# The message bias and the operand of the transposes in a graph network's end stage

## Chip, cores and metric

The kernel runs on one core of one Trainium2 chip. The metric is the device time of one execution in microseconds (us), shown as the median of several runs. The engines are named as in the profile: PE is TensorE (PEld its weight loads), DVE is VectorE, ACT is ScalarE, POOL is GpSimd, SP is SyncE.

## What is computed

A graph of 6250 nodes with 256 channels and 106250 edges goes through two layers, each closed by a residual and a layer norm. The first adds two weighted neighbour means. The second is a relational layer with Clifford linear maps:

```python
x = _layernorm(x + _L0_gnn_ref(x, edge_weight, edge_index), axis=-1)
...
m = clifford_linear(h_src * r_uv, msg_w, msg_b)
m = m * gate[:, :, None]
...
m = m * norm[:, None, None]
h_agg = jax.ops.segment_sum(m, dst, num_segments=num_nodes)
h_out = clifford_linear(h_hc + h_agg, upd_w, upd_b)
x = _layernorm(x + h_out, axis=-1)
```

Both linear maps act on 256 channels, so they can be folded into one 256x256 matrix applied after the sum over a node's edges. With S the sum over a node's edges of gated, scaled source rows times relation rows, and s the sum of the gates with the same weights, the last line per node becomes: layer norm of (nodes + dst_scale * (S @ both + s * msg_bias)). Here `nodes` already holds the first layer's result with the update map and its bias applied, `both` is the folded matrix and `msg_bias` the message bias passed through the update matrix.

## The kernel before, in words

The nodes lie in NB = 49 blocks of 128, a block's 256 channels along the free dimension of one tile. The long part of the program gathers rows by edge, multiplies and adds them: forward and backward passes for the first layer, then `edges1` (L1376 to L1393 on DVE, L1750 on PE, the gathers of L624 on POOL) for the second, 880 tiles of 128 edges. Its sums go to `acc1`, which holds for each block W1 = 258 columns: S in the first 256 and s in column 256.

The end stage follows when the last sum is in `acc1` (semaphore `acc1_added`). It handles the 49 blocks in BATCHES = 7 batches of BN = 7. Each engine has its own program, written out in order; semaphores tie them:

- ACT `stage(b)` (L912) copies the 256 columns of S from `acc1` into one of two `staged` buffers. It runs two blocks ahead.
- PE `turn(b)` (L1782) waits for the staged block and for the copy of the turned block before it, and transposes two 128x128 halves into the one PSUM bank `turned_bank`.
- ACT `copy_turned(b)` (L916) copies them to one of two `turned` buffers in SBUF.
- PE (L1794) multiplies the turned block by `both_t` into `linear_bank[b % 7]`, four f32 matmul records per block. Its order is turn(b+1), then the product of block b. It waits until the reader of block b - 7 has freed the bank.
- DVE `residual1(g)` has two operations per block: L1447 makes `agg_part` = s * msg_bias + the bank, L1450 makes `y1` = dst_scale * agg_part + nodes. Each is a SCALAR_TENSOR_TENSOR over 128x256.
- After seven blocks DVE `mean_and_var` runs seven BATCH_NORM_STATS2 (L1293), seven aggregates (L1298) and one addition of epsilon (L1301).
- ACT `root(g)` (L920) takes the square root of the batch's variances. It stands in ACT's order behind `copy_turned` of block 2 of the batch after, so ACT can't copy block 3 of a batch before DVE has finished the statistics of the batch before.
- DVE `coefficients1(g)` (L1435, L1437) runs after block 4 of the next batch, and ACT `normalise1(g, j)` (L928) writes batch g's output rows two batches later, one block at a time between its copies. SP stores each finished batch (L508).
- The last batch is normalised by DVE itself (L1469, L1473) and stored by L515 and L516.

POOL has nothing to do in this stage: its program ends with the last gather (L624). Early in the program it runs a few elementwise operations: L552 multiplies the relation rows by the gate weights, read with a stride of four elements, and L577 subtracts a bf16 part from an f32 tile.

## Time and profile before

| what | us |
|---|---|
| median of 3 runs | 3653.79 |
| lowest and highest of them | 3652.78, 3658.51 |
| the profiled execution's own time | 3660.8 |
| its span in the trace | 3658.8 |
| the end stage in it, from the last sum in `acc1` to the last instruction | about 3572.8 to 3652.8 |
| the last store landing | 3658.8 |

PE was busy for 2887.3 us of the span (79%), DVE 2637.3 (72%), POOL 2580.5 (71%), ACT 1468.0 (40%), and the mean granted TensorE clock was 0.977 of full speed. These shares are means over stages with different limits; nearly all of the span lies in the edge passes ahead of the end stage. The end stage is the last 2.3% of it, and it alone is touched by the change. Times in the rows below are us from the start of the span.

### The profile page before, as it was taken

The page shows a single profiled execution, that of the slowest core. Times are in us where ns is not written, and L with a number is a line of the kernel's source. Part 1 is how long each engine was busy: PE and PEld are TensorE (multiplying, and loading weights), DVE is VectorE, ACT ScalarE, POOL GpSimd, SP SyncE. Part 2 cuts the span into 40 slices and gives each one's busy share as a digit, 9 for nine tenths or more (in the row PEclk, how much of TensorE's full clock was granted, in tenths as well). Part 3 has the DMA queues.
Part 4 walks back from the last instruction along what each step waited for, and adds up shares of the span by engine and source line. Part 5 has one row for each costly group of instructions (what it writes and reads, how often), then busy time and mean ns, then how long its engine had stood idle before and what let it go on. Part 6 is the DMA issues. An engine that isn't in the chain of part 4 may idle for free.

```text
span 3658.8 us, 96904 instructions
## 1 busy us (share of the span) xinstructions
PE 2887.3 (79%) x22380; PEld 2324.8 (64%) x22381; DVE 2637.3 (72%) x9272; ACT 1468.0 (40%) x5424; POOL 2580.5 (71%) x2666
## 2 busy tenths in 40 slices
PE   7988899989988677777777777558788877777776
PEld 4888788878877566666666666435555554444445
DVE  7666666666666566666666666788888878787788
ACT  3665566656656444444444444421111111111105
POOL 2777777777777777777777777447777777777770
PEclk8999999999999899999999999879999999999999
DMA  5333333333322344444444444346556556565552
GB/s 140 109 106 106 102 106 106 106 103 106 106 101 100 121 144 143 141 144 141 142 144 142 142 144 140 114 152 181 174 174 181 173 174 178 173 182 174 173 179 72
DMA packets 375748, 506.44 MB, mean 138 GB/s; under 512 B 186608, under 2 KB 234296, under 8 KB 375596
## 3 DMA queue, kind: packets, MB, share of 16 engines
q0 software_dynamic: 98736, 234.36, 22.8%
q1 hardware_dynamic: 207465, 178.27, 16.8%
q10 hardware_dynamic: 69520, 93.50, 7.2%
q8 instruction: 10, 0.16, 0.0%
q14 instruction: 17, 0.14, 0.0%
HBM read 345.52 MB, written 160.33 MB: 138 GB/s over the span
## 4 chain that ended last, share of the span: by engine, by line
issue 24%; DMA 19%; POOL 19%; SPq 17%; DVE 14%; PE 3%; DVEq 2%; ACT 1%; POOLq 0%; ACTq 0%
POOL ring L605 17%; DMA ring<-scaled_nodes,gather_idx 13%; SPq L464 10%; SPq L415 6%; DMA records<-edge_records 5%; DVE product L1379 4%; DVE acc L1393 2%; POOL rows_by_source L590 2%; DVE ring L1367 1%; DVE product L1384 1%; SPq L451 1%; DVE onehot_w L1360 1%; DMA rows_by_source<-ring,scatter_idx 1%; DVEq L415 1%; DVE stats L1293 1%
## 5 line engine op out<-in xcount | busy, mean ns | idle before, releaser
L624 POOL DMA_INDIRECT ring<-scaled_nodes,gather_idx x880 | 858.1, 975 | 370.9 <-issue 361.1
L590 POOL DMA_INDIRECT rows_by_source<-ring,scatter_idx x880 | 870.2, 989 | 296.9 <-issue 184.8
L1575 PE MATMUL bank<-rel_parts,acc 125*128 125x258 bf16 x7920 | 963.3, 274 | 125.4 <-DVE acc L1146 123.7
L605 POOL DMA_INDIRECT ring<-in_x_dram,gather_idx x880 | 839.0, 953 | 285.3 <-issue 285.0
L1575 PEld LDWEIGHTS bank<-rel_parts,acc 125*128 125x128 bf16 x7920 | 757.2, 98 | 272.4 <-DVE acc L1146 165.0
L1750 PE MATMUL bank<-product,onehot_w 128*128 128x257 f32 x1760 | 503.6, 409 | 178.5 <-DVE product L1379 174.1
L1750 PEld LDWEIGHTS bank<-product,onehot_w 128*128 128x128 f32 x1760 | 292.2, 194 | 296.8 <-issue 201.5
L1717 PE MATMUL bank<-rel_parts,ring 125*128 125x257 bf16 x2640 | 379.4, 280 | 91.8 <-DVE ring L1367 91.8
L1230 DVE TENSOR_TENSOR acc<-acc,bank 128x129 f32 x880 | 255.0, 290 | 244.6 <-PE bank L1638 156.9
L876 ACT CAST gather_idx<-records 128x4 int32 (+1 forms) x220 | 43.3, 197 | 957.3 <-DMA ring<-scaled_nodes,gather_idx 957.3
L1393 DVE TENSOR_TENSOR acc<-acc,bank 128x257 f32 x880 | 367.9, 418 | 71.6 <-PE bank L1750 14.0
L1717 PEld LDWEIGHTS bank<-rel_parts,ring 125*128 125x128 bf16 x2640 | 245.7, 100 | 226.5 <-DVE ring L1367 163.1
L797 ACT ACTIVATE ring<-ring,weight 128x128 f32<-128x128 f32 x880 | 281.3, 390 | 254.5 <-DMA ring<-in_x_dram,gather_idx 239.3
L1146 DVE TENSOR_SCALAR acc<-types_early,iota_type 125x256 bf16<-125x256 bf16 (+1 forms) x1760 | 366.8, 295 | 7.3 <-ACT types_early L695 4.2
L702 ACT COPY product<-bank 128x258 f32<-128x258 f32 x660 | 225.4, 376 | 328.1 <-PE bank L1575 311.8
L1379 DVE TENSOR_TENSOR product<-ring 128x257 f32<-128x257 f32 x660 | 243.7, 424 | 140.8 <-DMA ring<-scaled_nodes,gather_idx 128.5
L1647 PE MATMUL bank<-ring,product 128*128 128x129 f32 x2200 | 298.8, 283 | 0.0
L1129 DVE SCALAR_TENSOR_TENSOR ring<-records,valid 128x4 f32<-128x4 f32 x220 | 37.5, 170 | 327.7 <-DMA rows_by_source<-ring,scatter_idx 327.7
L727 ACT ACTIVATE ring<-bank,weight 128x128 f32<-128x128 f32 x880 | 252.0, 371 | 52.8 <-issue 31.7
L1638 PE MATMUL bank<-ring,onehot_w 128*128 128x129 f32 x1760 | 245.1, 282 | 26.0 <-ACT ring L797 25.3
L1647 PEld LDWEIGHTS bank<-ring,product 128*128 128x128 f32 x2200 | 263.2, 191 | 3.6
L1584 PE MATMUL bank<-nodes,onehot_w 128*128 x1760 | 252.7, 287 | 0.0
(223 smaller groups left out, 3982.4 us busy)
## 6 DMA issues: line engine op xcount, KB each, us to landing
ring<-early_relation_rows SPq DMA_DIRECT2D x220, 387.0 KB
ring<-rows_by_source SPq DMA_DIRECT2D x220, 325.0 KB
early_relation_rows<-product ACTq DMA_DIRECT2D x220, 258.0 KB
early_relation_rows<-product ACTq DMA_DIRECT2D x220, 129.0 KB
records<-edge_records SPq DMA_DIRECT2D x880, 2.0 KB
rows_by_source<-ring,scatter_idx POOLq DMA_INDIRECT x880
ring<-in_x_dram,gather_idx POOLq DMA_INDIRECT x880
ring<-scaled_nodes,gather_idx POOLq DMA_INDIRECT x880
```

Of the source, the lines that this page charges most:

```text
L464: sp.dma_start(records[:, ds(i * (8 * UNROLL) + 4 * (q * UNROLL + s), 4)], rec_dram[ds(offsets[s], P), :]).then_inc(rec_in, 16)
L590: pool.indirect_dma_start(row_dram, bass.IndirectOffsetOnAxis(ap=scatter_idx[m][:, s:s + 1], axis=0), out_rows[m][:, s * W0:(s + 1) * W0], ...
L605: pool.indirect_dma_start(xg[q][:, s * H:(s + 1) * H], None, x_halves, bass.IndirectOffsetOnAxis(ap=gather_idx[q][:, s:s + 1], axis=0)).th ...
L624: pool.indirect_dma_start(hg[q][:, s * W1:(s + 1) * W1], None, h_dram, bass.IndirectOffsetOnAxis(ap=gather_idx[q][:, s:s + 1], axis=0)).th ...
L797: scaled = act.mul(xs[q][:, s * W0:s * W0 + H], xg[q][:, s * H:(s + 1) * H], weight[q][:, s:s + 1])
L1146: eq = dve.tensor_scalar(early_onehot[q][:, k * num * P:(k + 1) * num * P], types_early[0:RT, 0:num * P], iota_type[0:RT, k:k + 1], None, ...
L1379: dve.tensor_tensor(product[q][:, here], hg[q][:, here], rg[q][:, here], ALU.mult).then_inc(tile_product_ready, 1)
L1393: dve.tensor_tensor(here, here, bank[s % SUM_BANKS][:, 0:C + 1], ALU.add).then_inc(acc1_added, 1)
L1575: mm = pe.matmul(banks[t][:, 0:W1], early_onehot[q][:, c0:c0 + P], rel_part[part][:, k * W1:(k + 1) * W1], start=(part == 0 and k == 0), s ...
L1647: mm = pe.matmul(run_bank[q], run_onehot[q][:, j * P:(j + 1) * P], run_rows[q][:, j * W0:j * W0 + H + 1], start=(j == 0), stop=(j == RUN - 1))
L1717: mm = pe.matmul(row_bank[q][t][:, 0:C + 1], type_onehot[q][:, c0:c0 + P], rel_part[part][:, k * W1:k * W1 + C + 1], start=(part == 0 and ...
L1750: pe.matmul(bank[s % SUM_BANKS][:, 0:C + 1], onehot_w[q][:, s * P:(s + 1) * P], product[q][:, s * W1:s * W1 + C + 1], start=True, stop=Tru ...
```

## The change

`stage` goes: PE transposes straight out of `acc1`. The two DVE operations per block become one, y1 = dst_scale * bank + nodes. For that, POOL adds the bias part to `nodes` ahead of it: it first makes `bias_scale` = s * dst_scale for all 49 blocks (one operation over 128x49, in place of the dead `deg_src`), then adds to each block of `nodes` the term msg_bias * bias_scale[b]. The terms of blocks 0 to 13 are made by ACT, each right behind its copy of the turned block; those of blocks 14 to 48 by POOL itself, one block ahead of the addition. Eight term buffers lie where `staged` and `agg_part` were. DVE waits per block for PE and for POOL's addition, and its operation is what frees the linear bank (`linear_read`).

```diff
--- before.py
+++ after.py
@@ -254,8 +254,9 @@
         update_bank = bank[5]
         x1_turned_sb, x1_staged = w_nat[:, 0:C], w_nat[:, C:2 * C]
         assert 2 * BN * C <= 4 * UNROLL * W1 and 2 * BN * C + T <= NBX * W0
-        staged = [product[q][:, 0:C] for q in range(2)]
-        agg_part = [product[q][:, C:2 * C] for q in range(2)]
+        bias_scale = deg_src
+        TERMS, BY_ACT = 8, 2 * BN
+        bias_term = [product[k // 4][:, (k % 4) * C:(k % 4 + 1) * C] for k in range(TERMS)]
 
 
         wait_holder = sem("wait_holder")
@@ -389,12 +390,14 @@
         product_ready = sem("product_ready")
         summed1 = sem("summed1")
         acc1_added = sem("acc1_added")
-        staged_ready = sem("staged_ready")
+        bias_scale_ready = sem("bias_scale_ready")
+        act_term_ready = sem("act_term_ready")
+        pool_term_ready = sem("pool_term_ready")
+        bias_added = sem("bias_added")
         turned_done = sem("turned_done")
         turned_copied = sem("turned_copied")
         linear_done = sem("linear_done")
-        agg_ready = sem("agg_ready")
-        y1_ready = sem("y1_ready")
+        linear_read = sem("linear_read")
         stats1_ready = sem("stats1_ready")
         var1_ready = sem("var1_ready")
         eps1_added = sem("eps1_added")
@@ -624,6 +627,34 @@
                         pool.indirect_dma_start(hg[q][:, s * W1:(s + 1) * W1], None, h_dram,
                                                 bass.IndirectOffsetOnAxis(ap=gather_idx[q][:, s:s + 1], axis=0)
                                                 ).then_inc(rows_gathered[q], 16)
+
+
+            pool.wait_ge(fold_ready, 4)
+            pool.wait_ge(dst_scale_ready, 2)
+            pool.wait_ge(nodes_ready, NB)
+            pool.wait_ge(acc1_added, UNROLL * (G + 1))
+            pool.tensor_tensor(bias_scale[:, :], acc1[:, 0:NB * W1].rearrange("p (b w) -> p b w", w=W1)[:, :, C], dst_scale[:, :],
+                               ALU.mult).then_inc(bias_scale_ready, 1)
+            pool.wait_ge(bias_scale_ready, 1)
+
+            def term_product(b):
+                if b >= TERMS:
+                    pool.wait_ge(bias_added, b - TERMS + 1)
+                pool.tensor_tensor(bias_term[b % TERMS], msg_bias[:, :], bias_scale[:, b:b + 1].broadcast_to([P, C]),
+                                   ALU.mult).then_inc(pool_term_ready, 1)
+
+            def add_term(b):
+                if b < BY_ACT:
+                    pool.wait_ge(act_term_ready, b + 1)
+                else:
+                    pool.wait_ge(pool_term_ready, b - BY_ACT + 1)
+                here = nodes[:, b * C:(b + 1) * C]
+                pool.tensor_tensor(here, here, bias_term[b % TERMS], ALU.add).then_inc(bias_added, 1)
+
+            for b in range(NB):
+                if BY_ACT <= b + 1 < NB:
+                    term_product(b + 1)
+                add_term(b)
 
 
         @block.scalar
@@ -907,9 +938,10 @@
             copy_types(1, G, False)
 
 
-            def stage(b):
-
-                act.copy(staged[b % 2], acc1[:, b * W1:b * W1 + C]).then_inc(staged_ready, 1)
+            def term(b):
+                if b >= TERMS:
+                    act.wait_ge(bias_added, b - TERMS + 1)
+                act.mul(bias_term[b % TERMS], msg_bias[:, :], bias_scale[:, b:b + 1]).then_inc(act_term_ready, 1)
 
             def copy_turned(b):
                 act.wait_ge(turned_done, b + 1)
@@ -930,15 +962,13 @@
                 if j == BN - 1:
                     y.then_inc(out_built, 1)
 
-            act.wait_ge(acc1_added, UNROLL * (G + 1))
-            stage(0)
-            stage(1)
+            act.wait_ge(bias_scale_ready, 1)
             for g in range(BATCHES):
                 for j in range(BN):
                     b = g * BN + j
                     copy_turned(b)
-                    if b + 2 < NB:
-                        stage(b + 2)
+                    if b < BY_ACT:
+                        term(b)
                     if g >= 2:
                         normalise1(g - 2, j)
                     if g and j == ROOT_AT:
@@ -1442,18 +1472,14 @@
                     dve.wait_ge(out_built, g - 2)
                 for j in range(BN):
                     b = g * BN + j
-                    p = b % 2
                     dve.wait_ge(linear_done, b + 1)
-                    dve.scalar_tensor_tensor(out=agg_part[p], in0=msg_bias[:, :], scalar=acc1[:, b * W1 + C:b * W1 + C + 1],
-                                             in1=linear_bank[j][:, 0:C], op0=ALU.mult, op1=ALU.add).then_inc(agg_ready, 1)
-                    dve.wait_ge(agg_ready, b + (BN + 1))
-                    y = dve.scalar_tensor_tensor(out=y1[g % 3][:, j * C:(j + 1) * C], in0=agg_part[p],
-                                                 scalar=dst_scale[:, b:b + 1], in1=nodes[:, b * C:(b + 1) * C],
-                                                 op0=ALU.mult, op1=ALU.add)
+                    dve.wait_ge(bias_added, b + 1)
+                    dve.scalar_tensor_tensor(out=y1[g % 3][:, j * C:(j + 1) * C], in0=linear_bank[j][:, 0:C],
+                                             scalar=dst_scale[:, b:b + 1], in1=nodes[:, b * C:(b + 1) * C],
+                                             op0=ALU.mult, op1=ALU.add).then_inc(linear_read, 1)
                     if g and j == COEFFICIENTS_AT:
                         coefficients1(g - 1)
-                y.then_inc(y1_ready, 1)
-                dve.wait_ge(y1_ready, g + 1)
+                dve.wait_ge(linear_read, (g + 2) * BN)
                 if g >= 2:
                     dve.wait_ge(out_built, g - 1)
                 mean_and_var(y1[g % 3], g % 2, g + 1, under_root[g % 2][:, 0:BN], stats1_ready, var1_ready, eps1_added)
@@ -1461,7 +1487,7 @@
             dve.wait_ge(rel_rows_ready, PAIRS * sum(BY_PE))
             dve.wait_ge(dst_scale_ready, 2)
             dve.wait_ge(nodes_ready, NB)
-            dve.sem_inc(agg_ready, BN)
+            dve.sem_inc(linear_read, BN)
             for g in range(BATCHES):
                 residual1(g)
             last, q = BATCHES - 1, (BATCHES - 1) % 2
@@ -1775,11 +1801,10 @@
 
 
             def turn(b):
-                pe.wait_ge(staged_ready, b + 1)
                 if b:
                     pe.wait_ge(turned_copied, b)
                 for k in range(2):
-                    mm = pe.transpose(turned_bank[:, k * P:(k + 1) * P], staged[b % 2][:, k * P:(k + 1) * P], ident[:, :])
+                    mm = pe.transpose(turned_bank[:, k * P:(k + 1) * P], acc1[:, b * W1 + k * P:b * W1 + (k + 1) * P], ident[:, :])
                 mm.then_inc(turned_done, 1)
 
             pe.wait_ge(acc1_added, UNROLL * (G + 1))
@@ -1789,7 +1814,7 @@
                 if b + 1 < NB:
                     turn(b + 1)
                 pe.wait_ge(turned_copied, b + 1)
-                pe.wait_ge(agg_ready, b + 1)
+                pe.wait_ge(linear_read, b + 1)
                 for k in range(2):
                     mm = pe.matmul(linear_bank[b % BN][:, 0:C], turned[b % 2][:, k * P:(k + 1) * P],
                                    both_t[:, k * C:(k + 1) * C], start=(k == 0), stop=(k == 1))
```

## Rows read from the trace of the kernel before

**Rows 1.** The chain that ended last in the end stage: start us, us, what

```profile
3583.83 0.49 DVE product L1447
...
3594.91 2.39 DVE stats L1293 x7
...
3598.22 0.39 DVE product L1447
3598.64 0.48 DVE acc L1450
...
3604.43 0.50 DVE acc L1450
3604.95 2.40 DVE stats L1293 x7
...
3646.19 2.39 DVE stats L1293 x7
```

**Rows 2.** Busy time by stretch, PE, PEld, DVE, ACT, POOL, then PEclk, DMA, GB/s

```profile
3572.80:3577.00 4.20, 3.06 (x11) 2.41 (x12) 0.25 (x2) 2.07 (x6) 0.00 (x0) 0.68 0.02 4
...
3594.90:3604.95 10.05, 7.79 (x43) 6.31 (x43) 9.54 (x31) 7.66 (x23) 0.00 (x0) 1.00 0.12 39
...
3615.00:3626.10 11.10, 8.83 (x41) 7.16 (x40) 9.75 (x31) 7.58 (x22) 0.00 (x0) 0.85 0.21 71
```

**Rows 3.** Who waited for whom in the end stage: total, times, longest, us

```profile
ACT roots L920 <- DVE under_root L1301: 15.4, 7, 2.4
```

**Rows 4.** Timeline of the stage's start: start us, us, what [idle before]

```profile
3572.39 0.42 DVE L1393 TENSOR_TENSOR acc<-acc,bank 128x257 f32 x1 [0.33 <-PE bank L1750]
...
3573.39 0.41 PE L1782 MATMUL bank<-ident,product 128*128 128x128 f32 x2 [1.14 <-ACT product L912]
3573.84 0.37 ACT L916 COPY onehot_w<-bank 128x256 f32<-128x256 f32 x1 [0.28 <-PE bank L1782]
```

**Rows 5.** Timeline around the root of the first batch

```profile
3588.01 0.17 DVE L1301 TENSOR_SCALAR under_root<-mean_var 128x7 f32<-128x7 f32 x1
...
3588.22 0.21 ACT L920 ACTIVATE roots<-under_root 128x7 f32<-128x7 f32 x1 [2.41 <-DVE under_root L1301]
3588.33 0.35 ACT L916 COPY onehot_w<-bank 128x256 f32<-128x256 f32 x1
...
3588.83 0.41 PE L1782 MATMUL bank<-ident,product 128*128 128x128 f32 x2 [1.78 <-ACT onehot_w L916]
...
3589.07 1.03 PE L1794 MATMUL bank<-both_t,onehot_w 128*128 128x256 f32 x4
...
3592.33 1.03 PE L1794 MATMUL bank<-both_t,onehot_w 128*128 128x256 f32 x4
```

**Rows 6.** Groups of the end stage: busy us, mean ns of one, idle before

```profile
L928 ACT ACTIVATE acc<-ring,shift,rroots 128x256 f32<-128x256 f32 x28 | 17.0, 608 | 0.0
```

**Rows 7.** POOL's groups of the whole run: busy us, mean ns, idle before

```profile
L577 POOL TENSOR_TENSOR product<-product,rel_parts 125x1032 f32<-125x1032 f32 x2 | 4.3, 2138 | 5.0 <-ACT rel_parts L660 3.9 <-ACT rel_parts L668 1.2
L552 POOL TENSOR_TENSOR product<-product,ring 125x256 f32<-125x256 f32 x4 | 4.1, 1057 | 12.6 <-DMA gate_bb<-in_L_gnn_gate_b_dram 12.6
...
L537 POOL MEMSET pad_rec<- 128x1 f32 x1 | 0.1, 102 | 0.0
```

**Rows 8.** Timeline, DVE beside a running POOL operation, 40 to 47 us

```profile
40.01 1.24 DVE L1038 SCALAR_TENSOR_TENSOR acc<-acc,bank 1x440 f32<-1x440 f32 x2 [1.14 <-PE bank L1508]
...
40.80 2.14 POOL L577 TENSOR_TENSOR product<-product,rel_parts 125x1032 f32<-125x1032 f32 x1 [3.85 <-ACT rel_parts L660]
...
41.28 2.13 DVE L1040 TENSOR_SCALAR acc<-acc 1x880 int32<-1x880 f32 x1
...
45.87 0.83 DVE L1077 TENSOR_SCALAR acc<-tile_base 1x880 int32<-1x880 f32 x1 [2.46 <-issue]
```

**Rows 9.** One line of DVE, all its instructions: ns min/median/max, starts

```profile
L988 DVE TENSOR_SCALAR acc<-acc x98: 360/374/1029, 8.6 to 59.3; 125x850 bf16<-125x850 bf16 x98
```

**Rows 10.** Timeline of the tail: the first store of the last batch

```profile
3652.39 0.32 SPq L515 DMA_DIRECT2D out_dram<-acc  x1
```

## The prediction

> **What bounds the end stage now.** I read the chain that ended last first. From the end of the first batch it stays on DVE: seven statistics, seven aggregates, the epsilon, then two SCALAR_TENSOR_TENSOR per block, again and again [rows 1]. One batch is 3604.95 - 3594.91 = 10.04 us. One block's pair takes about 0.91 us, of which L1447 to L1450 is 3598.64 - 3598.22 = 0.42. The table by stretch says the same: DVE is busy for 9.54 of 10.05 us, PE for 7.79 and ACT for 7.66 [rows 2]. So DVE's count of operations sets the pace, and POOL is empty. The second thing to see is a hand-over that DVE's slowness hides: ACT stands 15.4 us in all at the square root, up to 2.4 us at a time, until the statistics are done [rows 3], and while it stands there PE gets no turned block.
>
> **What the removed operation opens, and what is late next.** Take L1447 away and DVE's own work per batch is 10.04 - 7 x 0.42, about 7.1 us. PE needs one block each (3592.33 - 3589.07) / 3 = 1.09 us [rows 5], 7.6 us per batch at the full clock. Neither is the new period, because ACT's root ties them into a ring. Its length, piece by piece:
> - Statistics to the end of the epsilon: 3594.91 to 3598.22 [rows 1], 3.31 us.
> - Epsilon's end (3588.01 + 0.17 = 3588.18) to root, copy of block 3, transposes of block 4 and the product of block 3, which starts at 3589.07 [rows 5]: 0.89 us.
> - Products of blocks 3 to 6 of the batch: 3589.07 to 3592.33 + 1.03 = 3593.36 [rows 5], 4.29 us.
> - Hand-over to DVE, 0.04 as between epsilon and root, and the last y until the statistics start, 3604.95 - 3604.43 = 0.52 [rows 1, 5]: 0.56 us.
>
> The sum is 9.05 us. Blocks 0 to 2 of a batch are made by PE during the statistics, so they don't add to it. In the ring PE idles some 1.4 us per batch. The gain per batch is therefore 1.0 us and not the 2.9 that the removed operation was busy.
>
> **Start.** Today the last sum ends at 3572.81, the staging copy has to come first, and the first copy of turned data starts at 3573.84 [rows 4]. Without staging, PE can start its transposes some 0.14 after the sum, as it does behind ACT's copy [rows 5], at 3572.95, and need the same 0.45 until ACT's copy: 3573.40, 0.44 us earlier. ACT also waits for POOL's bias_scale. That is one strided operation of 49 elements. At the dearest rate of an element that POOL shows, L552's (1.057 - 0.10) / 256 = 3.7 ns [rows 7], it is 0.10 + 0.18 = 0.28 us, inside the 0.59 us that the first transposes take; cover gone, it would cost at most that once. The last block of the first batch saves L1447 too, 0.49 us and the gap behind it, 0.52 [rows 1]. Together 0.96 us. PE's clock is at 0.68 on average in the first 4.2 us [rows 2], its lower level (1.2 GHz) for part of it, after the edge stage's thinner last pieces; I assume that it rises with the work, not at a fixed moment.
>
> **Six periods.** From the first statistics to the last, today 3584.87 (3583.83 plus the pair's 1.04) to 3646.19 [rows 1] is 61.32 us, of which the batch at 3615 is 11.10 with the clock at 0.85 [rows 2]. New: 6 x 9.05 = 54.3, less 0.2 for the last product, which has no transposes ahead of it: 54.1. I count no fall of the clock, as PE idles for shorter stretches. Gain 7.2 us, 1.05 of which is that one slow batch and may be absent from other runs.
>
> **POOL.** Is it in time? It has no operation of this shape in the trace. L577 over 1032 elements takes 2.138 us, a one-element MEMSET 0.102 [rows 7]: 1.97 ns an element, so 0.61 us for 256. L552 over 256 takes 1.057, but it reads one operand with a stride of four elements; the new ones read contiguous rows or one repeated element. The lower bound is a few ns over nothing (hidden anyway), the upper is L552's 1.057. I take 0.61, as L577 is the nearer in its access. For blocks 0 to 13 POOL only adds, one operation per 1.09 us of PE: hidden. The ACT term is priced as L928, 0.608 [rows 6]; copy, term and addition end at 0.35 + 0.61 + 0.05 + 0.61 = 1.62 us, while the product of the same block ends 3589.07 + 1.03 - 3588.33 = 1.77 us after the copy starts [rows 5]. ACT's load falls: 14 terms come, 49 staging copies go, and no block has both a term and a normalisation. From block 14 on POOL has two operations per block, 14 per batch, 8.5 us against 9.05: hidden by 0.04 us per operation. The wait of POOL for its own products is one operation old when it comes, and queued behind it is only the next addition. If an operation costs over about 0.65 us, POOL is the bound.
>
> That sum is by the nearest row. The Trainium skill, page "GPSIMD Engine Reference", section "Performance versus the Vector engine", gives 4497 ns for a two-input f32 add of 2048 elements on GpSimd and calls it the wrong engine for elementwise work; as an estimate that is some 0.65 us for 256, right at the limit, and the sum would hardly move.
>
> **A cost that isn't in the diff.** While POOL's L577 ran (40.80 to 42.94), a DVE TENSOR_SCALAR from SBUF to SBUF took 2.13 us; the like one later, with POOL idle, 0.83. The SCALAR_TENSOR_TENSOR with one operand in PSUM, which overlapped the same POOL operation, kept its 0.6 each [rows 8]. L988, also TENSOR_SCALAR, has a median of 374 ns and a maximum of 1029, one POOL operation of L552's length [rows 9, 7]. So some DVE operations wait until a POOL operation ends. The new y reads PSUM and one SBUF tile and should go free. The epsilon, L1301, is a TENSOR_SCALAR from SBUF to SBUF and lies in the ring; with POOL back to back it waits for half an operation, 0.3 us, in five of the batches: 1.5 us. Lower end 0, upper end a whole operation each, 3 us.
>
> By the skill's "Advanced Engine Details and Errata", section "GPSIMD Details", the two engines share an interface and DVE operations in a two-port mode or with two SBUF inputs conflict. The rows above agree; by that rule L1437, two SBUF inputs, is held as well, but it stands between PE-paced blocks with 0.6 us of slack.
>
> **Sum.** -0.96 - 7.2 + 1.5 = -6.7 us. The tail behind the last statistics holds none of the touched operations: 3646.19 to the store at 3652.39, and its landing [rows 1, 10].  The profiled execution would go from 3660.8 to 3654.1. The median of the runs lies 7.0 lower; the same difference gives 3647.1.
>
> **Rivals.** (a) The ring holds, and nothing is held by POOL, or the clock goes my way: -8.2 or a little more, 3645.5. For it: the held operation is tiny. Chance 0.3, beside 0.3 for the sum as written.
> (b) POOL sets the pace mildly, 0.65 to 0.83 us per operation: dispatch between dependent operations is dearer than L577's share. Block 13's addition is done by about 3591.9; 70 operations follow, then y. At 0.75: 3591.9 + 52.5 + 0.5 = 3644.9 against 3646.19 for the last statistics, with 0.5 for small holds: about -1, 3653. Chance 0.22. At 0.77 the gain is gone: the break-even.
> (c) Slower, the place being the same pair of operations per block: at L552's pace, 1.03 us apart, the last statistics start at 3591.9 + 72.1 + 0.5 = 3664.5, +18.3: 3672. It decides from 0.88 us on (+7.3). Against: the stride. For: the only 256-element row. Chance 0.1.
> (d) The statistics too are held by POOL. Seven at 0.61 each instead of 0.34 between, and aggregates alike, add 4 us and more per batch in five batches, +20 and less the gain: about 3667. Against, and weakly: they read one tile, at 2.39 / 7 / 256 = 1.3 ns an element [rows 1], where L1077, whose like was held, takes 0.83 / 880 = 0.9 ns [rows 8], so they don't look like the same fast kind. Chance 0.08.
>
> **Numbers.** A measurement can tell from no change about 0.2%, 7.3 us. Sum and (a) together span 3643.5 to 3649.5 and lie astride of that mark (3646.5): of their 0.6, some 0.37 faster and 0.23 same. (b) gives 0.21 same and 0.01 slower, (c) and (d) 0.18 slower. That makes 0.37, 0.44, 0.19. The range from 3642.5 to 3656 holds sum, (a) and nearly all of (b), and leaves out (c) and (d).
>
> **What would show it.** In the profile after: the distance between batches of statistics 9.0 to 9.4 us (10.04 before); ACT still waits for L1301 at the root, and PE for ACT, once per batch, 1.4 us; POOL's new rows at 0.6 us each, their last addition ahead of y by more than a microsecond; DVE's L1301 between 0.17 and 0.8. If instead DVE's y waits for POOL from block 14 on, (b) or (c) is right, and POOL shows no idle time. If L1293 is longer than 0.41, (d) is. If periods are near 7.6, the ring was misread.

## The result, and the profile after

The changed kernel is slower. Its median is 3681.24 us (six runs, 3677.92 to 3683.38), that of the kernel before 3655.5 (six runs, 3652.78 to 3658.83): ratio 1.007, 95% interval 1.0058 to 1.0081, +25.7 us. In the trace the end stage, from the last sum's end to the end of the span, takes 3680.0 - 3571.49 = 108.5 us against 3658.8 - 3572.81 = 86.0 before, +22.5. Ahead of the stage, where the code is the same, the changed kernel's trace is 1.3 us shorter, so the two profiled executions are 21.2 us apart. The medians are 25.7 apart; the 3 us between that and the stage's 22.5 are in no trace here.

The chain that ended last, in the end stage of the changed kernel (start us, us, what), answers to [rows 1]:

```profile
3580.87 2.40 DVE stats L1323 x7
...
3589.86 2.40 DVE stats L1323 x7
...
3593.01 0.52 DVE under_root L1331
...
3597.13 33.45 DVE shift L1467
3630.61 0.60 ACT acc L960
...
3632.21 1.71 PE bank L1819 x4
...
3640.61 2.39 DVE stats L1323 x7
...
3649.59 2.40 DVE stats L1323 x7
...
3667.33 2.40 DVE stats L1323 x7
```

Wherever nothing is held, one batch is 3589.86 - 3580.87 = 8.99 us, against 9.05 forecast for the ring. But between the second batch and the next one in full stands a single VectorE operation of 33.45 us. It is L1467, the small negated mean (128x7) that was L1437 before. Its line, and the table by stretch (PE, PEld, DVE, ACT, POOL, PEclk, DMA, GB/s, as [rows 2]):

```profile
L1467 DVE SCALAR_TENSOR_TENSOR shift<-mean_var,rroots x6: 167/167/33443, 3587.8 to 3665.5; 128x7 f32<-128x7 f32 x6
```

```profile
3572.00:3576.00 4.00, 3.50 (x20) 3.04 (x21) 0.97 (x2) 3.12 (x8) 2.18 (x3) 1.00 0.00 0
...
3610.00:3630.00 20.00, 0.00 (x0) 0.00 (x0) 20.00 (x1) 0.00 (x0) 20.00 (x33) 0.50 0.00 0
3640.60:3649.60 9.00, 7.83 (x44) 6.47 (x43) 6.56 (x25) 6.21 (x17) 0.00 (x0) 1.00 0.32 106
```

For 20 us VectorE is in one instruction, GpSimd is never idle, and PE and ACT do nothing. PE idles, and its granted clock is 0.50, its lower level of 1.2 GHz; the four-matmul group that comes first behind the hold takes 1.71 us on the chain (0.87 elsewhere). The timeline at both ends of the hold, VectorE and GpSimd:

```profile
3596.50 0.48 DVE L1477 SCALAR_TENSOR_TENSOR acc<-bank,dst_scale,nodes 128x256 f32<-128x256 f32 x1 [0.60 <-PE bank L1819]
3596.90 0.19 DVE L1465 RECIPROCAL rroots<-roots 128x7 f32<-128x7 f32 x1
3597.13 33.44 DVE L1467 SCALAR_TENSOR_TENSOR shift<-mean_var,rroots 128x7 f32<-128x7 f32 x1
3630.49 0.86 DVE L1477 SCALAR_TENSOR_TENSOR acc<-bank,dst_scale,nodes 128x256 f32<-128x256 f32 x2
```

```profile
3587.17 0.73 POOL L652 TENSOR_TENSOR nodes<-nodes,product 128x256 f32<-128x256 f32 x1 [0.36 <-ACT product L944]
3587.85 0.61 POOL L643 TENSOR_TENSOR product<-msg_bias,deg_src 128x256 f32<-128x256 f32 x1
...
3596.66 0.60 POOL L643 TENSOR_TENSOR product<-msg_bias,deg_src 128x256 f32<-128x256 f32 x1
3597.23 0.72 POOL L652 TENSOR_TENSOR nodes<-nodes,product 128x256 f32<-128x256 f32 x1
...
3629.74 0.71 POOL L652 TENSOR_TENSOR nodes<-nodes,product 128x256 f32<-128x256 f32 x1
3630.42 0.63 POOL L643 TENSOR_TENSOR product<-msg_bias,deg_src 128x256 f32<-128x256 f32 x1
3631.01 1.41 POOL L652 TENSOR_TENSOR nodes<-nodes,product 128x256 f32<-128x256 f32 x2
```

GpSimd's pairs follow each other every 1.25 us from 3587.17 on, without a gap. A held operation should have got in at the first boundary, 3597.2. It ended only at 3630.57, some fifty boundaries later: just behind an addition that had ended at 3630.45, with the next product under way and two additions still to come. The stream went on without a pause to its end at 3632.42. From here on "stream" means GpSimd operations without a pause between them, "held" that a short operation takes longer than its 0.17 us, and "starved" that it is held for over 5 us; the longest hold short of that took 2.05. The groups of the changed stage (busy us, mean ns, idle before):

```profile
L652 POOL TENSOR_TENSOR nodes<-nodes,product 128x256 f32<-128x256 f32 x49 | 35.1, 718 | 6.5 <-ACT product L944 6.3
L1467 DVE SCALAR_TENSOR_TENSOR shift<-mean_var,rroots 128x7 f32<-128x7 f32 x6 | 34.3, 5713 | 0.2
L643 POOL TENSOR_TENSOR product<-msg_bias,deg_src 128x256 f32<-128x256 f32 x35 | 21.1, 604 | 0.0
L1323 DVE BATCH_NORM_STATS2 stats<-ring 128x6 f32<-128x256 f32 x35 | 11.9, 413 | 0.2
L944 ACT ACTIVATE product<-msg_bias,deg_src 128x256 f32<-128x256 f32 x14 | 7.2, 512 | 0.0
```

The stage adds up. To the first statistics it is 3580.87 - 3571.49 = 9.38 us (12.06 before), six periods 86.46 (61.32), the tail 12.67 (12.61): +22.5. Without the hold the six periods would be 5 x 8.99 + 8.76 = 53.7, so the hold costs 32.8 us and turns a gain of 10.3 into a loss.

### The profile page after: what moved, and what is told of

It reads as the page before. It is cut to its first block, busy times and chain, and to the rows that moved or that the text cites. A ratio compares the mean times of both kernels' runs of the same rounds, so it can differ in the third digit from the quotient of the medians.

```text
span 3680.0 us, 96906 instructions
## 1 busy us (share of the span) xinstructions
PE 2885.5 (78%) x22380; PEld 2328.8 (63%) x22381; DVE 2650.9 (72%) x9223; ACT 1459.8 (40%) x5389; POOL 2639.0 (72%) x2751
## 4 chain that ended last, share of the span: by engine, by line
issue 23%; DMA 20%; POOL 18%; SPq 16%; DVE 14%; PE 4%; DVEq 2%; ACT 1%; POOLq 0%; ACTq 0%
POOL ring L608 16%; DMA ring<-scaled_nodes,gather_idx 13%; SPq L467 9%; SPq L418 6%; DMA records<-edge_records 5%; DVE product L1409 4%; DVE acc L1423 2%; POOL rows_by_source L593 2%; DVE ring L1397 2%; DMA rows_by_source<-ring,scatter_idx 1%; SPq L454 1%; DVE onehot_w L1390 1%; DVE product L1414 1%; PE bank L1776 1%; DVE shift L1467 1%
```

## The experiments

In all of them the stage's length is compared as above (before 86.0, changed 108.5), since the body ahead of it wanders: the last sum ended between 3560.6 and 3578.1 us in the twenty traces. Each length is that of one trace. "Shift" is L1467, "epsilon" L1331, a TENSOR_SCALAR from SBUF to SBUF; lines move by one or two with an edit.

**1. One operand of the shift in PSUM.** The means are first copied to a free half of a linear bank, and the coefficients stand ahead of block 4's y.

```diff
+                dve.tensor_copy(mean_ps, pairs_of(mean_var[q], 0)).then_inc(mean_copied, 1)
...
-                dve.scalar_tensor_tensor(out=shift[q][:, :], in0=pairs_of(mean_var[q], 0), scalar=-1.0,
+                dve.wait_ge(mean_copied, g + 1)
+                dve.scalar_tensor_tensor(out=shift[q][:, :], in0=mean_ps, scalar=-1.0,
```

> The changed kernel, with one edit: the batch means are first copied to the free half of a linear bank in PSUM, and the shift reads them there, so that VectorE's shift has one SBUF tensor instead of two. It also stands ahead of block 4's y instead of behind it. Theory A (VectorE instructions with two SBUF tensors can't start while GpSimd issues back to back): no instruction of VectorE is held over 0.6 us, statistics follow each other every 9.0 to 9.2 us, the span of the end stage shrinks by some 33 us against the changed kernel, the time is about 3647 us, ratio to the kernel before about 0.998. Rival B (any short VectorE instruction from SBUF is starved once GpSimd has no gap): another one, the new copy, the reciprocal or the epsilon, shows a stall of 20 us or more, and the time stays near 3680.

Measured: 3675.48 us, ratio 1.0066 (1.0052 to 1.008). The shift takes 0.17, and the epsilon is starved in its place:

```profile
L1333 DVE TENSOR_SCALAR under_root<-mean_var x14: 170/172/30091, 2343.9 to 3661.6; 128x7 f32<-128x7 f32 x14
```

So it isn't the two SBUF inputs. **The control** has only the coefficients moved:

```diff
+                    if g and j == COEFFICIENTS_AT:
+                        coefficients1(g - 1)
                     dve.scalar_tensor_tensor(out=y1[g % 3][:, j * C:(j + 1) * C], in0=linear_bank[j][:, 0:C],
...
-                    if g and j == COEFFICIENTS_AT:
-                        coefficients1(g - 1)
```

> Control for the run above: the changed kernel with the shift only moved ahead of block 4's y, still with two SBUF tensors. Theory A: one shift is held for 30 to 34 us, time near 3680. Rival C (the stall was a coincidence of phase between the shift and GpSimd's pairs): with the moment moved by some 0.5 us the stall goes or gets much shorter, time near 3650.

Measured: 3677.49 us, one run. The same epsilon is starved, until GpSimd's last addition ends at 3627.50. Here the shift came 0.4 us earlier in its batch and was held 0.54 us only, 9.57 us into the stream but 3.21 us behind the epsilon's end, where the changed kernel's came 3597.13 - 3593.53 = 3.60 behind it. Neither of the two expectations held: the shift wasn't starved, and the time didn't fall.

```profile
3597.42 30.11 DVE L1331 TENSOR_SCALAR under_root<-mean_var 128x7 f32<-128x7 f32 x1
3626.76 0.74 POOL L652 TENSOR_TENSOR nodes<-nodes,product 128x256 f32<-128x256 f32 x1
```

**2. All terms made by ACT**, GpSimd only adds.

```diff
-        TERMS, BY_ACT = 8, 2 * BN
+        TERMS, BY_ACT = 8, NB
```

> The changed kernel with all 49 bias terms made by ScalarE, so that GpSimd has one addition per block and stands idle some 0.36 us between them. Theory A: no shift is held over 0.8 us. ScalarE then has copy, term and normalisation per block, about 0.27 + 0.42 + 0.50 = 1.19 us, above PE's 1.09, so the period of a batch is 9.3 to 9.6 us; about 3650 us, ratio 0.998 to 0.999. Rival B: a stall remains whenever GpSimd runs next to the shift, near 3660 or above.

Measured: 3644.91 us (12 runs), ratio 0.9982 (0.9974 to 0.9991), stage 76.9. No hold is over 0.37 us. The batches are 9.20 us apart. GpSimd only adds here, with gaps between the additions, and the stage is 9.1 us shorter than before.

**3. GpSimd's product as TENSOR_SCALAR.**

```diff
-                pool.tensor_tensor(bias_term[b % TERMS], msg_bias[:, :], bias_scale[:, b:b + 1].broadcast_to([P, C]),
-                                   ALU.mult).then_inc(pool_term_ready, 1)
+                pool.tensor_scalar(bias_term[b % TERMS], msg_bias[:, :], bias_scale[:, b:b + 1], None,
+                                   ALU.mult).then_inc(pool_term_ready, 1)
```

> The changed kernel with GpSimd's products written as a tensor times a per-partition scalar: one tensor operand instead of two. GpSimd still has no gap. If the repeated tensor operand of the product is what starves VectorE, no hold over 0.7 us and about 3648. If any stream without a gap does, a hold of 20 us or more stays, near 3675.

Measured: 3658.09 against 3650.37, one run each; stage 86.2. The product takes 0.92 us, dearer than the two-input form's 0.60, so a pair is 1.6 us and GpSimd sets the pace. Holds reach 1.22 us (shift) and 1.04 (epsilon), and none is starved, in a GpSimd stream of 57 us without a gap.

**4. GpSimd waits for its own last addition** ahead of each product.

```diff
-                if b >= TERMS:
-                    pool.wait_ge(bias_added, b - TERMS + 1)
+                pool.wait_ge(bias_added, b - 1)
```

> The changed kernel; GpSimd waits ahead of each of its products until its own last addition has finished, so that it runs empty once per pair. Theory F (VectorE gets in only when GpSimd has nothing queued): no hold over 1.3 us. The pair then takes about 1.35 to 1.45 us instead of 1.25, 9.5 to 10.2 us per batch of seven against the ring's 9.0, so GpSimd sets the pace from block 14 on: 3650 to 3656. Rival: the holds stay, near 3680.

Measured: 3650.18 against 3650.37, one run each; stage 78.6. Longest holds 0.52 and 0.39 us; each wait costs GpSimd some 0.1 us, and the batches stretch to 9.6 us.

**5. A busy GpSimd beside the kernel before.** Three kernels: 40 equal additions, 30 pairs as in the change, 45 products, put in the end stage; none of their results is used. The first:

```diff
+            for k in range(40):
+                if k >= 4:
+                    pool.wait_ge(busy_done, k - 3)
+                pool.tensor_tensor(w_nat[:, (k % 4) * C:(k % 4 + 1) * C], msg_bias[:, :], upd_bias[:, :], ALU.add
+                                   ).then_inc(busy_done, 1)
```

> The kernel before, with 40 additions of 128x256 f32 on GpSimd back to back from the start of the end stage, into a tile that nothing reads: 40 x 0.68 = 27 us of GpSimd, to about 3600 in the trace. Theory A: the first y (two SBUF tensors) is held for over 20 us until GpSimd has run dry, and all later ones are normal; about 22 to 25 us over the kernel before. Rival D (a VectorE instruction waits only for the GpSimd operation that is under way): every y in that stretch is longer by up to 0.7 us, none by more, some 20 of them; 5 to 14 us over the kernel before.

> The kernel before, with 30 pairs on GpSimd from the start of the end stage, as the changed kernel has them: a product with one operand repeated along the row, then an in-place addition of the product before, each with the waits that they have there; 30 x 1.25 = 38 us, nothing reads the result. Theory E (only this alternating stream starves VectorE): one VectorE instruction with two SBUF tensors, a y, a shift, or an epsilon is held for over 15 us until the stream ends; 10 to 35 us over the kernel before. Rival D (VectorE gets in when the running GpSimd operation ends, as beside the 40 equal additions): no hold over 0.7 us, 0 to 6 us over the kernel before.

> The kernel before, with 45 products on GpSimd back to back (one operand repeated along the row), 45 x 0.57 = 26 us, nothing reads them. Theory E in the form that the repeated operand is what starves: a hold over 10 us. In the form that the alternation is needed, or that two different instructions are: no hold over 0.7 us, about the time of the kernel before.

Measured, one run each: 3654.5 against 3651.52; 3673.87 and 3667.72 against 3650.37. The stages are 85.7, 94.7 and 87.5. The streams last up to 41 us, and nothing is starved. But VectorE's big y, which has both tensor operands in SBUF, is held in most cases: typically 1.01 us in the pairs and 0.90 in the products instead of 0.48, beside the additions only three times in twenty. Here VectorE asks about every microsecond while it works on blocks. The epsilon comes 3.2 us behind the last y; six epsilons did so 15 to 32 us into these streams, and none took over 0.50 us, as this one beside the pairs:

```profile
3604.65 1.02 DVE L1474 SCALAR_TENSOR_TENSOR ring<-product,dst_scale,nodes 128x256 f32<-128x256 f32 x1
...
3608.86 0.50 DVE L1325 TENSOR_SCALAR under_root<-mean_var 128x7 f32<-128x7 f32 x1
```

**6. Measuring streams behind the end of the kernel before.** VectorE signals, GpSimd runs a stream, and VectorE makes small requests in the form of shift or epsilon into it.

```diff
+            for r in range(54):
+                pool.wait_ge(go, r + 1)
...
+                    pool.tensor_tensor(here, here, slots[k % 8], ALU.add).then_inc(bench_done, 1)
```

> The kernel before, and behind its last output 54 short stretches that only measure. In each GpSimd runs without a gap, 12 pairs as the changed kernel has them, or 24 equal additions, or 12 pairs whose product takes a per-partition scalar (in turn), while VectorE asks three times, at six different phases, with an epsilon (128x7, SBUF to SBUF), a shift (128x7, two SBUF tensors) or a y of two SBUF tensors (128x256). The time is long on purpose of this and says nothing. Theory G (phase: a request that falls near the end of a GpSimd operation isn't served until the stream changes): in the pairs some requests are held for the rest of the stretch, 5 to 15 us, others for less than 1.3 us, and which depends on the phase; none are in the 24 equal additions. Theory H (only the changed kernel's own surroundings do it): no hold over 1.3 us anywhere.

Measured: 162 requests. The 108 short ones take 0.76 us at most, the two forms alike, and the big ones 1.07 at most. None is starved.

**7. An operation queued behind it?** Waits of VectorE for its own shift and epsilon, so that nothing stands queued behind them:

```diff
+                dve.wait_ge(coef_ready, BATCHES + g + 1)
...
+                dve.wait_ge(eps1_added, g + 1)
```

> The changed kernel with one edit: VectorE waits for its own shift and for its own epsilon before it goes on, so that no y is queued right behind them. GpSimd's stream and every operand are unchanged. Theory J (a short instruction that wants the shared port starves only when the next VectorE instruction, a y, stands queued behind it without a wait): no hold over 0.7 us, period 9.0 to 9.3 us, about 8 us below the kernel before, ratio 0.9975 to 0.9985. Rival G (phase and the gapless stream alone): one hold of 25 us or more stays, ratio 1.006.

Measured: 3683.17 us (5 runs), ratio 1.0081 (1.0067 to 1.0095). The shift takes 35.35 us. That theory fell: nothing is queued behind the shift, and it is starved all the same. The same question in measuring streams of 12 pairs, with followers of four kinds:

> The kernel before, and behind its last output 64 stretches that only measure, each with 12 GpSimd pairs as in the changed kernel. VectorE asks three times per stretch, at eight phases, with an epsilon or a shift, and right behind it, with no wait between, stand: nothing; two y as in the changed kernel (first operand PSUM, second SBUF); two operations as L1447 (first SBUF, second PSUM); two operations with both in SBUF. Theory J: with y behind, some requests are held for the rest of the stretch, 5 to 15 us; with nothing behind, none over 0.8 us, and the operations of the kernel before (first SBUF, second PSUM) also none, as beside the pairs in the kernel before. Rival: no hold over 1.3 us in any of the four.

Measured: of 192 requests 189 are held 0.81 us or less, and three are starved, for 5.77, 5.66 and 5.65 us, until their streams end. All three came 9.33 to 9.45 us after their stream's start. Behind one of them stood two y, behind the other two operations like L1447. The 176 requests earlier than 9.2 us were all let in, and so were the thirteen others that came later. In the changed kernel the shift came at 3597.13 - 3587.17 = 9.96 us. So the age of the stream came into view.

**8. Shorter streams in the changed kernel.** GpSimd waits for its own last addition ahead of every fourth product, or every twelfth:

```diff
-                    pool.wait_ge(bias_added, b - TERMS + 1)
+                    pool.wait_ge(bias_added, b - 1 if (b - BY_ACT) % 4 == 0 else b - TERMS + 1)
```

> The changed kernel with one difference: ahead of the product of every fourth block from block 14 on, GpSimd waits for its own last addition, so that its gapless stretches last 4 x 1.25 = 5 us instead of 33. Theory L (a short VectorE request is missed at every boundary only once GpSimd has run without a gap for some 9 us): every hold of the shift L1467 and the epsilon L1331 stays under 0.8 us, the statistics follow at 9.0 to 9.3 us, and the end stage is some 7 us shorter than before, ratio near 0.998. Rival M (chance or the place of the request alone decides, and a gap every 5 us alters nothing): one hold of 20 us or more stays, ratio near 1.007.

> The same with the wait ahead of every twelfth block, so that gapless stretches last about 12 x 1.25 = 15 us. Theory L: starvation is possible again, and a starved request ends at the next gap, so that a hold is at most 15 us less the 9 at which it begins, some 6 us; at most 6 us longer than the run with every fourth, ratio 0.998 to 1.001. Rival M: a hold that lasts over 20 us, past the gaps, ratio near 1.007. Rival N (a wait of its own inside the stretch doesn't end a hold): the hold of 30 us stays as in the changed kernel.

Measured: every fourth, 3651.87 us (11 runs), ratio 0.9982 (0.9973 to 0.9991), stage 76.4; every twelfth, 3665.47 (8 runs), ratio 1.002 (1.001 to 1.0031), stage 93.0. The shift's line in each (ns min/median/max), and the timeline of one hold with the GpSimd operations around the wait:

```profile
L1467 DVE SCALAR_TENSOR_TENSOR shift<-mean_var,rroots x6: 167/275/280, 3582.8 to 3628.4; 128x7 f32<-128x7 f32 x6
```

```profile
L1467 DVE SCALAR_TENSOR_TENSOR shift<-mean_var,rroots x6: 167/2940/7097, 3587.0 to 3649.2; 128x7 f32<-128x7 f32 x6
```

```profile
3596.47 5.85 DVE L1467 SCALAR_TENSOR_TENSOR shift<-mean_var,rroots 128x7 f32<-128x7 f32 x1
...
3601.58 0.71 POOL L652 TENSOR_TENSOR nodes<-nodes,product 128x256 f32<-128x256 f32 x1
3602.37 0.61 POOL L643 TENSOR_TENSOR product<-msg_bias,deg_src 128x256 f32<-128x256 f32 x1
```

Every twelfth gives three holds, 5.85, 7.10 and 5.71 us, each ending at the next wait (3602.3 here), where GpSimd pauses for 0.08 us. They began 9.27, 8.01 and 8.83 us into their streams. So the expectation of at most 6 us more than with every fourth missed: it counted one hold where three came, and the stage is 16.6 us longer. Every fourth has streams of 5 us, no hold over 0.67, and the batches 8.81 to 9.47 us apart. A pause of 0.08 us was enough to end each of the three holds.

**9. What a stream and its requests must be like.** Three more kernels with measuring streams, of 30 pairs (37.5 us) or 48 additions (32.7 us).

> The kernel before, and behind its end 16 measuring streams of GpSimd operations: 12 streams of 30 pairs (product and addition, some 37 us each) and 4 of 48 additions alone (some 33 us). In each, VectorE makes short requests about 2 us apart at shifting phases, epsilon and shift form in turn. Not a timing. Theory L: no request starts within 9 us of its stream's start and is held over 0.8 us; of the later ones some are starved until the stream's end, so that a stream with a starved request has none after it. Rival M: starved requests are found within the first 9 us as well. Rival O (only streams of pairs do it): none in the streams of additions alone.

> The kernel before, and behind its end 24 measuring streams of GpSimd operations: 18 of 30 pairs (some 37 us) and 6 of 48 additions alone. Unlike the long streams before, with requests 1.2 us apart, VectorE's short requests are about 2.4 us apart in a third of the streams, and about 4.5 us apart in the others, where a first request comes at 5 us or only at 15 us. Not a timing. Theory L2 (two things together make a request starve: a gapless stream older than 8 us, and no short request that waited in it for some 2.4 us or more before): some of the requests older than 8 us are starved until the stream's end, in at least 3 of the 18 streams of pairs, none younger. Rival P (starvation has to do with the streams of VectorE and TensorE work around it, not with the spacing): none starved here. Rival O: starved ones in streams of pairs alone, none in streams of additions.

> The kernel before, and behind its end 24 measuring streams of 30 GpSimd pairs, eight of each of three kinds in turn: the product as TENSOR_SCALAR; both operations TENSOR_TENSOR; both TENSOR_TENSOR, but with a wait for GpSimd's own last addition ahead of every fourth product. VectorE's short requests are about 4.5 us apart in all. Not a timing. Theory L2 (an uninterrupted stream older than 8 us and a request 2.4 us or more behind the last one) as it stands: the second kind starves a request in at least seven of eight streams, the third in none, and the first in most of its eight too. L2 with the addition that the changed kernel with TENSOR_SCALAR products suggests, where nothing starved in a stream of 57 us (a TENSOR_SCALAR in the stream has the effect of a wait): none in the first kind. Rival P (it was something else in that kernel): the first kind starves like the second.

The first of the three was sent for age alone, and it starved none of its 224 requests. Every starved request in these kernels was held until its stream's end. The first two kernels, the plain pairs of the third and the streams of 12 pairs of experiment 7 give for requests that came later than 9.2 us into their stream, by the time since VectorE's last short request had ended:

| since the last request, us | requests | starved |
|---|---|---|
| 0.9 to 1.4 | 172 | 0 |
| 1.8 to 2.3 | 75 | 1 |
| 2.4 to 3.4 | 16 | 3 |
| 3.9 to 4.4 | 19 | 19 |

Of 248 requests earlier than 8 us none is starved. Between 8 and 9.2 us none of 24 that came up to 2.6 us behind the last, and 5 of 14 that came later behind it. So age alone is not the condition; age and spacing together are. The end stages of the other kernels agree. In the changed kernel and in those of experiments 1, 7 and 8, seven shifts and epsilons came later than 8 us into their stream and 3.6 us or more behind the last such request, and all seven were starved. The control's shift, at 3.21 us, was not, nor were the six epsilons of experiment 5, 3.2 us behind a y. The middle kernel's first request of a third of its streams was meant for 15 us and came at 9. Its streams of additions alone starved a request in each of the four that had the wide spacing, so pairs aren't needed. One starved request and the one ahead of it, VectorE alone:

```profile
3703.68 0.48 DVE L1536 SCALAR_TENSOR_TENSOR acc<-mean_var,rroots 128x7 f32<-128x7 f32 x1
3708.43 23.95 DVE L1534 TENSOR_SCALAR acc<-mean_var 128x7 f32<-128x7 f32 x1
```

The stream began at 3694.75, so these came at 8.93 and 13.68 us. The third kernel has three kinds side by side, eight streams each, all with the wide spacing. A product as TENSOR_SCALAR: none starved, longest hold 2.05 us. That one was held past two boundaries and let in at the third:

```profile
4552.29 2.05 DVE L1534 TENSOR_SCALAR acc<-mean_var 128x7 f32<-128x7 f32 x1
4552.69 0.93 POOL L647 TENSOR_SCALAR product<-msg_bias,dst_scale 128x256 f32<-128x256 f32 x1
4553.58 0.73 POOL L661 TENSOR_TENSOR nodes<-nodes,product 128x256 f32<-128x256 f32 x1
4554.28 0.93 POOL L647 TENSOR_SCALAR product<-msg_bias,dst_scale 128x256 f32<-128x256 f32 x1
```

Plain pairs: one starved in eight of eight streams. Plain pairs with a wait every fourth product: none, 0.77 us at most, the stream 38.28 us long instead of 37.55. Both forms of request are hit.

**10. The terms shared out, the root later.** ACT makes the terms of even blocks as well, so GpSimd pauses once in two blocks; and ACT's root stands behind block 4's copy instead of block 2's, to open the ring. Beside it, all terms by ACT with the same root.

```diff
-    ROOT_AT, COEFFICIENTS_AT = 2, 4
+    ROOT_AT, COEFFICIENTS_AT = 4, 4
...
+        by_act = [b < 2 * BN or b % 2 == 0 for b in range(NB)]
```

> The changed kernel with two edits: from block 14 on ScalarE makes the terms of the even blocks and GpSimd those of the odd ones, so GpSimd needs 1.93 us per two blocks against PE's 2.18 and stands still in between; and the root stands behind block 4's copy instead of block 2's, so that the statistics no longer hold up ScalarE's copies. If holds need a GpSimd without gaps, none over 1.3 us. If the ring through the root is what limits (9.0 us per batch), the period falls to PE's 7.6 to 7.9 us, and the time to 3637 to 3641, ratio 0.9955 to 0.9965. Rival (something else sets 9.0): period 9.0, ratio 0.998.

> As the run with all terms by ScalarE, and with the root behind block 4's copy: one edit against that run. Ring theory: the period falls from 9.3 to 8.2 to 8.5 us, which is ScalarE's 1.19 us per block, 5 to 6 us below that run, ratio 0.9965 to 0.997. Rival: no change against it, 0.998.

Measured: shared, 3639.32 us (5 runs), ratio 0.9945 (0.9931 to 0.9958), stage 70.4; all by ACT, 3645.98 (6 runs), ratio 0.9967 (0.9952 to 0.9981), stage 72.0. Two batches of the first, by stretch, and the epsilon that marks them:

```profile
3598.36:3605.94 7.58, 7.58 (x43) 6.45 (x43) 6.67 (x24) 7.26 (x20) 6.86 (x11) 1.00 0.38 124
3605.94:3613.53 7.59, 7.59 (x43) 6.53 (x43) 6.49 (x24) 7.12 (x20) 7.08 (x12) 1.00 0.36 122
```

```profile
3598.36 0.51 DVE L1332 TENSOR_SCALAR under_root<-mean_var 128x7 f32<-128x7 f32 x1
...
3605.95 0.33 DVE L1332 TENSOR_SCALAR under_root<-mean_var 128x7 f32<-128x7 f32 x1
```

PE is busy for the whole of a batch of 7.58 us, and no hold is over 0.51 us. This is the fastest version run, and it beats both kernels, although the clock in its trace's first 4 us was 0.50. Against experiment 2 the run with all terms by ACT has one edit, the later root. Its batches are up to 8.2 us apart where experiment 2 had 9.2, and the stage is 4.9 us shorter, although its clock stood at 0.72 in the first 4 us and at 1.00 in experiment 2's. So the ring through the root, which the changed kernel has as well, set experiment 2's pace. The epsilons of one batch and the next, experiment 2 first:

```profile
3596.50 0.17 DVE L1331 TENSOR_SCALAR under_root<-mean_var 128x7 f32<-128x7 f32 x1
...
3605.70 0.17 DVE L1331 TENSOR_SCALAR under_root<-mean_var 128x7 f32<-128x7 f32 x1
```

```profile
3601.78 0.17 DVE L1331 TENSOR_SCALAR under_root<-mean_var 128x7 f32<-128x7 f32 x1
...
3609.99 0.17 DVE L1331 TENSOR_SCALAR under_root<-mean_var 128x7 f32<-128x7 f32 x1
```

The later root in the kernel before, without the rest, wasn't run.

## Why the prediction was wrong

It said 3647.1 us, from 3642.5 to 3656, and 3681.2 was measured. The mechanism that the gain rests on was right. One step failed, and it is the one where the hold by GpSimd was priced.

- **The ring through ACT's root:** 9.05 us was forecast, 8.99 measured, and it ended at 8.76 before the last batch. ACT waited for the epsilon at the root 11.8 us in seven times, 2.0 at most (15.4 and 2.4 in [rows 3]):

```profile
ACT roots L952 <- DVE under_root L1331: 11.8, 7, 2.0
ACT acc L960 <- DVE shift L1467: 32.4, 1, 32.4
```

- **Start:** 0.44 us earlier was forecast for the first copy, and it starts 3572.08 - 3571.49 = 0.59 after the sum instead of 1.03: exactly that. But the first batch came 2.68 us earlier, not 0.96. The granted clock was 1.00 in these first 4 us instead of the 0.68 of [rows 2]. Two of the measuring kernels, which compute what the kernel before does up to there, had 1.00 as well, and their first statistics started 10.39 and 10.51 us after the last sum; against those 9.38 is 1.0 to 1.1 us. So the term was right, and the other 1.6 us are the clock's, which at this place differs from run to run (0.55 to 1.00 in the nine traces whose code is that of the kernel before up to there).
- **The price of a POOL operation:** 0.61 forecast, 0.604 for the product and 0.718 for the addition in place. The two overlap by 0.03 us at each boundary, so a pair takes 1.25 and a batch of seven pairs 8.8 us of 8.99, inside the cover, with little to spare. Rivals (b) and (c) did not occur. bias_scale took 0.30 (0.28 forecast), ACT's term 0.512 (0.608).
- **Rival (d), the statistics held:** no. L1323 takes 428 ns at most, beside back-to-back POOL operations too, and L1293 took as much before. The y with one operand in PSUM is free as well, 486 ns at most.
- **The epsilon:** held once, for 0.51 in place of 0.17 us, 0.3 in all where 1.5 were forecast for five batches. But that is because GpSimd's stream ran out while the shift starved, so that later epsilons had nothing beside them.
- **The step that failed:** "L1437, two SBUF inputs, is held as well, but it stands between PE-paced blocks with 0.6 us of slack". That it is held was right, as was its slack; the bound was wrong. I took for granted from [rows 8, 9] that a hold ends with the one POOL operation under way, at most a whole one. That was no upper end: the rows showed holds beside one single POOL operation each, and could say nothing of a stream of them. The hold took 33.4 us, and 32.8 of it came out at the end. The sum also counted no fall of the clock, and in the hold it fell to 0.50. Rivals (c), 3672, and (d), 3667, forecast a loss too, but for reasons that did not occur: a dearer POOL operation, and statistics held one by one.

With the hold taken away and all else left (a wait every fourth product) the stage is 76.4 us, 9.6 shorter than before; by the sum, without its 1.5 us of holds, 8.2. The fairer comparison is with the measuring kernel of experiment 7, whose end stage is that of the kernel before, but with the clock at 1.00 in the first 4 us and no slow batch (six periods of 60.3 us). To its last statistics it takes 70.7 us, the version with the waits 63.8: 6.9 us less, where the sum without its slow batch gives 7.1. By the times of whole executions that version's ratio is 0.9982, the same as the forecast's 3647.1 over 3653.8. That four digits agree is luck, given its interval of 0.9973 to 0.9991. The sign of the result was the hold's alone.

**What is shown and what is not.** Shown: the starved request is not tied to its form (shift, epsilon), to the operands (one SBUF input or two), to what is queued behind it or to the kernel's own work around it; it occurred only in a GpSimd stream of TENSOR_TENSORs without a pause, older than some 8 to 9 us, with no other request in the last two to four microseconds; and a wait of GpSimd for its own last operation ends it or keeps it away. The change brings about both, the stream and the lack of requests: it fills GpSimd, and by moving y's operand to PSUM it takes away the requests that came every microsecond (experiment 5, where they still came, starved none). Not shown is why. A possible reason is in the Trainium skill, page "GPSIMD Engine Reference", section "Instruction dispatch": consecutive Pool instructions are no barrier between GpSimd's eight cores, each of which starts the next as soon as its own share is done. If they drift apart, there may be no moment at which all have left the shared interface, and a wait on their own completion would bring them together again. No run here looks into the single cores; that pauses of 0.08 us ended holds agrees with it, and that frequent requests prevent starving would too, if each hold brings the cores into step. Three things stay open: why the stream with a TENSOR_SCALAR never starved a request; whether the age counts in time or in GpSimd operations; and why the changed kernel's shift got in 1.8 us before its stream ended, at a boundary like the fifty before it, when the other starved requests all ended with a pause or with the stream.

## What to carry to other kernels

If work goes to an idle engine, ask whom it shares an interface with, and ask not only how long a conflict lasts by one instance, but whether anything bounds it: a hold seen beside one operation says nothing of a stream. Where GpSimd must run back to back beside VectorE, let it wait for its own last result every few operations (some 0.1 us each here) or leave it natural gaps, and look for the maximum in a line's durations, not its mean: 167/167/33443 was the whole story. And when the removed operation opens a ring, look at the ring again: sharing the terms and taking the root two blocks later brought the stage to 70.4 us, where the change with its holds cured stood at 76.4.

## What the runs showed of the hardware

- A short VectorE operation from SBUF to SBUF beside a GpSimd stream of 128x256 operations usually gets in when the operation under way ends (0.17 to 0.83 us in all), but can starve, here for up to 35.35 us, if the stream is older than 8 to 9 us and the last such request lies some 4 us back: 24 of 24 TENSOR_TENSOR streams with that spacing had a starved one. With requests about every microsecond there was none in 172. All but one of the starved requests ended with the stream or with a pause in it of 0.08 us.
- GpSimd, 128x256 f32: addition in place 0.72 us, product with one repeated operand 0.60, but TENSOR_SCALAR with a per-partition scalar 0.92, dearer than either.
- VectorE operations that a busy GpSimd did not hold: SCALAR_TENSOR_TENSOR with one operand in PSUM (486 ns at most), BATCH_NORM_STATS2 (428 at most). A SCALAR_TENSOR_TENSOR with both operands in SBUF mostly went from 0.48 to 1.01 us beside pairs.
- The granted TensorE clock stood at 0.50 (1.2 GHz) while PE idled in the hold, and the first product behind it took 1.71 us instead of 0.87 on the chain.
